# A transformer layer on one core: projections put ahead of the score maxima, the first loads in token halves, one norm on GpSimd

## The chip, the cores and the metric

The kernel runs on one core of one Trainium2 chip. The metric is the time of one execution on the device, in microseconds (us); several runs of the kernel before gave a median of 543.76 us, from 542.32 to 543.96. The engines are named as in the profile: PE is TensorE, PEld its weight loads, DVE VectorE, ACT ScalarE, POOL GpSimd and SP SyncE, which issues most of the DMAs. An ending q (SPq, ACTq) is the engine's queue of issues.

## The reference

One transformer layer with modulation by a condition vector, for 2 sequences of 1024 tokens, 256 features, 16 heads of 16 features, and a hidden layer of 1024:

```
xn = layernorm(x) * ln1_w + ln1_b
shift_a, scale_a = split(t_emb @ wt_attn + bt_attn)
xn = xn * (1 + scale_a) + shift_a
q, k, v = heads(xn @ wq + bq), heads(xn @ wk + bk), heads(xn @ wv + bv)
attn = softmax(q @ k.T / sqrt(16))
x = x + merge(attn @ v) @ wo + bo
xn = modulated layernorm of x with ln2_w, ln2_b, wt_ffn, bt_ffn
x = x + gelu(xn @ w1 + b1) @ w2 + b2
```

All in float32.

## The kernel before, in words

Each engine has its own list of instructions, written out by hand; semaphores order the engines among each other. The 2048 tokens are 16 tiles of 128, in four groups `tg` of four tiles; groups 0 and 1 are the first sequence. The 32 heads of both sequences are handled as 16 pairs `p`, four pairs to a block `k` of 128 features (blocks 0 and 1 belong to the first sequence).

**Pieces.** The work beside the scores is cut into pieces, each with a name: ("T", tg, c) transposes the normalised group tg, feature half c, and ScalarE evicts it to `xn_t` with the modulation as scale and bias. ("Q", k, h) and ("K", k, h) project block k for token half h; each has two pieces, one for each feature half, and ScalarE adds the bias while it evicts them to one of three buffers of `full`. Each is then split in a high and a low part in `parts` (`split`): VectorE does so for block 0, GpSimd for the later blocks. ("V", tg, h) projects the values of two token tiles. "turn" transposes the row maxima of a pair, "out" the weighted values. In the profile, line 534 is T, 544 is Q and K, 555 is V, 562 is turn, 723 evicts T, 729 evicts Q and K, 733 evicts V, 871 and 873 are VectorE's split and 437 and 439 GpSimd's.

**Stack.** `load_head` (line 348) copies the parts of one head by three DMAs (three products of high and low parts) from `parts` into one of four slots of `stack`, two heads to a slot, 48 rows each. The first four pairs are loaded in the head: SP issues 21 of the 24, ScalarE the three of the second head of pair 0. They wait for four splits (`full_split`), so for both token halves. A row of ones under the keys (GpSimd's memset, line 430) makes room for the row of the maxima, which SP stores into the stack (`store_max`, line 390).

**Steps.** After the head (`head_work`), a loop runs over s = -13 to 127. Unit s + 13 computes four tiles of scores for the maxima (`score_max`, line 636), VectorE reduces each from PSUM (line 896). Step s + 2 computes four tiles of scores once more, transposed and with the maxima subtracted (`score_exp`, line 648), ScalarE takes their exponentials (line 751), and step s weighs the values with them (`weigh_values`, line 665). So s = -13 to -3, the ramp, has maxima alone; exponentials begin with s = -2. Side pieces (`side_work`) are given to steps by `spread`, two to a step in the ramp; there the function `sequence` puts the first piece of a step between its second and third maximum and the rest at the end (`split_side`).

**Banks.** `plan` walks through all pieces in TensorE's order with fixed costs and gives each the one of seven PSUM banks that comes free first; the eighth holds the weighted values. The result is fixed when the program is built. The head's small products use banks 4, 5 and 6 by number.

**Head.** VectorE computes moments and variances of the groups (823, 826), ScalarE the square root (714), VectorE the reciprocal and the normalised tiles `xhat` (838), which has room for one sequence; groups 2 and 3 follow late in the head. `columns` copies vectors that TensorE transposed, `modulation` makes scale and shift from the condition. `zero_sums` are products with zeros into the eighth bank, which give TensorE something to do.

Of the kernel before, what the change touches and what calls it, by code (L numbers as in the profile page):

```python
# [22 lines left out]
def layer_program(nc, x, cond, ln1_w, ln1_b, ln2_w, ln2_b, wq, bq, wk, bk, wv, bv, wo, bo,  # L23
# [4 lines left out]
    HD = D // H  # L28
# [26 lines left out]
    with ExitStack() as ctx:  # L55
# [114 lines left out]
        def block_items(k):  # L170
            return [(side, k, tgl) for tgl in range(2) for side in "QK"]

        head_work = (pieces(("T", 0, 0), ("T", 0, 1)) + pieces(*block_items(0)[:2]) +
                     pieces(("T", 1, 0), ("T", 1, 1)) + pieces(*block_items(0)[2:]) +
                     pieces(("V", 0, 0), ("V", 0, 1), ("V", 1, 0)))
# [47 lines left out]
        def split_side(s):  # L223

            return s < -AHEAD and bool(side_work[s])

        def sequence(s):
# [4 lines left out]
            for couple in range(4):  # L232
                if couple == PV_AT and s >= 0:
                    line.append("PV")
                if couple == W_AT and not split_side(s):
                    line.append("W")
                if couple == 2 and split_side(s):
                    line.append("W0")
# [6 lines left out]
            if W_AT == 4 or split_side(s):  # L245
                line.append("W")
# [5 lines left out]
        def plan():  # L252
# [24 lines left out]
            for piece in head_work:  # L277
                visit(piece, 0.9)
            for s in range(-LEAD, STEPS):
                unit, step = s + LEAD, s + AHEAD  # L280
                for token in sequence(s):
                    if token == "PV":
                        clock["pe"] += 1.0
                    elif token == "W":
                        for piece in side_work[s][1 if split_side(s) else 0:]:
                            visit(piece, 0.9 if piece[0] in "QKVO" else 0.5)
                    elif token == "W0":
                        for piece in side_work[s][:1]:
                            visit(piece, 0.9)
# [58 lines left out]
        def load_head(engine, p, h):  # L348
# [3 lines left out]
            for t, (q_part, k_part) in enumerate(TERMS):  # L352
                row = ROWS * h + t * HD
                engine.dma_start(stack[row:row + HD, slot:slot + 2, :].bitcast(F32),
                                 parts[p0:p0 + HD, q_part:3 + k_part:2 + k_part - q_part, :].bitcast(F32)
                                 ).then_inc(stack_in[p % SLOTS], 16)

# [4 lines left out]
        LOADS = 2 * len(TERMS) * 16  # L362
# [4 lines left out]
        def _(sp):  # L367
# [51 lines left out]
        def _(pool):  # L419
# [21 lines left out]
            def split_block(k):  # L441

                for p in range(PER_BLOCK * (k - 1), PER_BLOCK * k):
                    pool.wait_ge(stack_in[p % SLOTS], LOADS * (p // SLOTS + 1))
# [45 lines left out]
        def _(pe):  # L490
# [31 lines left out]
            def side_piece(kind, *rest):  # L522
# [147 lines left out]
            for piece in head_work:  # L670
                if piece == ("V", 0, 0, 0):
# [5 lines left out]
            for s in range(-LEAD, STEPS):  # L677
                unit, step = s + LEAD, s + AHEAD
                maxima, scores = unit < STEPS, 0 <= step < STEPS
                if maxima and unit % TB == 0:  # L680
                    p = unit // TB
                    pe.wait_ge(stack_in[p % SLOTS], LOADS * (p // SLOTS + 1))
# [3 lines left out]
                for token in sequence(s):  # L686
                    if token == "PV":
                        weigh_values(s)
                    elif token == "W":
                        for piece in side_work[s][1 if split_side(s) else 0:]:  # L690
                            side_piece(*piece)
                    elif token == "W0":
                        for piece in side_work[s][:1]:
# [12 lines left out]
        def _(act):  # L706
# [109 lines left out]
        def _(dve):  # L816
            nc.vector.memset(eps_col[:, :], EPS).then_inc(stats_step, 1)
            nc.vector.memset(out_t[:, :], 0.0).then_inc(zeros_made, 1)

            def stats(tg):  # L820
                dve.wait_ge(x_in[tg], 16)
                for t in range(4 * tg, 4 * tg + 4):
                    nc.vector.bn_stats(bn[:, t, :], x_sb[:, t, :]).then_inc(stats_step, 1)
                dve.wait_ge(stats_step, 1 + 4 * (tg + 1))
# [4 lines left out]
            def normalise(tg):  # L829
                dve.wait_ge(std_ready, tg + 1)  # L830
                tiles = slice(4 * tg, 4 * tg + 4)
                nc.vector.reciprocal(rstd[:, tiles], std[:, tiles]).then_inc(rstd_ready, 1)
                dve.wait_ge(rstd_ready, tg + 1)
                if tg >= 2:

                    dve.wait_ge(act_psum, place["T", tg - 2, DC - 1])
                for t in range(4 * tg, 4 * tg + 4):
# [178 lines left out]
```

## Time and profile before

| | us |
|---|---|
| median of the runs | 543.76 |
| profiled execution | 544.22 |
| its span, first to last instruction | 542.4 |
| TensorE busy | 522.0 |
| VectorE busy | 409.1 |
| ScalarE busy | 338.4 |
| GpSimd busy | 83.9 |

The time of an execution is a little longer than the span, which ends with the last instruction. The busy times are those of the whole span and add up stages that have different limits. The mean granted clock of TensorE was 0.978 of full speed.

### The profile page before, as it was taken

Reading aid. Unit: us, or ns where it says so; the run is one execution under the profiler, and the core shown is the slowest. Engines: PE = TensorE matmul, PEld = TensorE weight load, DVE = VectorE, ACT = ScalarE, POOL = GpSimd, SP = SyncE. Lnnn points to the kernel's source line nnn. Section 1 sums busy time; section 2 is a strip of 40 time slices with the busy share of each in tenths; the row PEclk is TensorE's granted clock in tenths of the full one; section 3 lists DMA queues with packets and bytes.
Section 4 is the critical chain, followed back from the end, with each engine's and each line's share of the span. In section 5 each row is a group of like instructions: output and inputs, shape, how many; then the busy total and the mean of one; then the engine's idle time right before and its main releaser. Section 6 shows DMA issues by size and latency. Waiting matters only on the chain.

```text
span 542.4 us, 7826 instructions
## 1 busy us (share of the span) xinstructions
PE 522.0 (96%) x2876; PEld 247.8 (46%) x2876; DVE 409.1 (75%) x770; ACT 338.4 (62%) x624; POOL 83.9 (15%) x82
## 2 busy tenths in 40 slices
PE   7879999999999999999999999999999999999996
PEld 4353543333333333333334443334333368778885
DVE  5546988999998789999878999999992048445270
ACT  1321347877877778788777777888788861514141
POOL 0500980000001250000121003720000001500000
PEclk9787988999999999999999999999999999999999
DMA  8078300404314041340404132240000000010011
GB/s 276 16 117 160 141 2 1 59 2 58 45 17 59 2 57 20 43 59 1 60 1 60 15 46 30 31 60 1 2 2 1 1 2 0 1 39 23 17 40 39
DMA packets 12093, 21.75 MB, mean 40 GB/s; under 512 B 2164, under 2 KB 8728, under 8 KB 11544
## 3 DMA queue, kind: packets, MB, share of 16 engines
q1 hardware_dynamic: 11120, 19.82, 21.8%
q10 hardware_dynamic: 936, 1.44, 0.8%
q8 instruction: 23, 0.38, 0.3%
q14 instruction: 14, 0.11, 0.1%
HBM read 6.44 MB, written 2.10 MB: 16 GB/s over the span
## 4 chain that ended last, share of the span: by engine, by line
PE 89%; DVE 5%; ACT 4%; issue 1%; DVEq 0%; ACTq 0%
PE psum L665 23%; PE psum L636 20%; PE psum L628 16%; PE psum L648 12%; PE psum L544 7%; PE psum L555 3%; DVE neg_half L896 3%; PE psum L586 3%; ACT probs L751 2%; PE psum L568 2%; ACT out_t L791 1%; PE psum L594 1%; PE psum L575 1%; PE psum L496 1%; PE psum L562 1%
## 5 line engine op out<-in xcount | busy, mean ns | idle before, releaser
L896 DVE TENSOR_REDUCE neg_half<-psum 128x1 f32<-128x512 f32 x512 | 321.1, 683 | 38.8 <-PE psum L636 35.2
L751 ACT ACTIVATE probs<-psum 128x512 f32<-128x512 f32 x512 | 269.1, 604 | 73.8 <-PE psum L648 73.6
L648 PE MATMUL psum<-stack 49*128 49x512 f32 x512 | 185.9, 454 | 1.4
L636 PE MATMUL psum<-stack 48*128 48x512 f32 x512 | 174.1, 449 | 5.5 <-issue 3.1
L636 PEld LDWEIGHTS psum<-stack 48*128 48x128 f32 x512 | 80.2, 187 | 149.9 <-ACT probs L751 72.9
L665 PE MATMUL psum<-probs,v_sb 128*17 128x512 f32 x1024 | 136.4, 605 | 0.3 <-ACT probs L751 0.2
L648 PEld LDWEIGHTS psum<-stack 49*128 49x128 f32 x512 | 79.3, 186 | 35.6 <-ACT probs L751 29.2
L628 PE MATMUL psum<-xn_of,w_high 128*128 128x512 f32 x128 | 41.4, 404 | 1.2 <-DVE x_sb L931 1.2
L966 DVE CAST stack<-hid_full 128x512 fp32r<-128x512 f32 x32 | 14.7, 461 | 36.6 <-ACT hid_full L759 36.5
L437 POOL CAST parts<-full 128x512 fp32r<-128x512 f32 x12 | 7.3, 610 | 219.8 <-ACT full L729 186.9
L759 ACT ACTIVATE hid_full<-psum,cols 128x512 f32<-128x512 f32 x32 | 21.7, 689 | 29.6 <-PE psum L628 29.6
L628 PE MATMUL psum<-stack,w_high 128*128 128x512 f32 x128 | 39.6, 390 | 0.0
L665 PEld LDWEIGHTS psum<-probs,v_sb 128*17 128x17 f32 x1024 | 17.0, 95 | 38.2 <-ACT probs L751 22.1
L628 PEld LDWEIGHTS psum<-xn_of,w_high 128*128 128x128 f32 x128 | 23.4, 188 | 6.9 <-DVE x_sb L931 1.6
L628 PEld LDWEIGHTS psum<-stack,w_high 128*128 128x128 f32 x128 | 23.9, 188 | 5.0
L628 PE MATMUL psum<-xn_of,w_low 128*128 128x512 f32 x64 | 25.3, 395 | 0.0
L628 PE MATMUL psum<-stack,w_low 128*128 128x512 f32 x64 | 24.9, 389 | 0.0
L544 PE MATMUL psum<-xn_t,wq_sb 128*128 128x512 f32 x32 | 20.6, 743 | 4.4 <-ACT xn_t L723 4.4
L729 ACT ACTIVATE full<-psum,cols 128x512 f32<-128x512 f32 x16 | 11.0, 688 | 21.3 <-PE psum L544 21.0
L918 DVE RECIPROCAL rsum<-psum 128x16 f32<-128x16 f32 x16 | 4.0, 249 | 26.8 <-PE psum L568 26.8
L746 ACT ACTIVATE mlp_out_t<-psum,cols 128x512 f32<-128x512 f32 x8 | 5.5, 687 | 28.5 <-PE psum L628 28.5
L968 DVE TENSOR_TENSOR stack<-hid_full,stack 128x512 fp32r<-128x512 f32 x32 | 22.4, 702 | 1.1
(79 smaller groups left out, 355.5 us busy)
## 6 DMA issues: line engine op xcount, KB each, us to landing
stack<-parts SPq DMA_DIRECT2D x93, 128.0 KB, 4.4
w_sb<-in_L_cond_w SPq DMA_DIRECT2D x2, 1024.0 KB, 7.4
out_dram<-x_sb SPq DMA_DIRECT2D x8, 256.0 KB, 2.2
x_sb<-in_x SPq DMA_DIRECT2D x3, 512.0 KB, 7.3
x_sb<-in_x ACTq DMA_DIRECT2D x1, 512.0 KB, 3.5
attn<-in_L_cond_wt_attn ACTq DMA_DIRECT2D x1, 512.0 KB, 6.6
attn<-in_L_cond_wt_ffn SPq DMA_DIRECT2D x1, 512.0 KB, 8.0
stack<-neg_max_t SPq DMA_DIRECT2D x32, 4.0 KB
```

Of the source, the lines that this page charges most:

```text
L544: mm = nc.tensor.matmul(to, (wq_sb if kind == "Q" else wk_sb)[:, piece, c * P:(c + 1) * P], xn_t[:, piece, tokens], start=(piece == 0), st ...
L555: last = nc.tensor.matmul(to[:, piece * D:(piece + 1) * D], xn_t[:, k, token:token + P], wv_sb[:, k, :], start=(k == 0), stop=(k == DC - 1))
L586: last = nc.tensor.matmul(to[:, piece * D:(piece + 1) * D], attn_t[:, tg % 2, k, at:at + P], wo_sb[:, k, :], start=(k == 0), stop=(k == DC ...
L628: mm = nc.tensor.matmul(to, w[a], act[b], start=first and i == 0, stop=last and i == 2)
L636: nc.tensor.matmul(psum[:, bank["M", unit, side, h], :], stack_side(p, h, KS, 0)[:, qc * P:(qc + 1) * P], stack_side(p, h, KS, 1)[:, side ...
L648: nc.tensor.matmul(psum[:, bank["E", step, j], :], stack_side(p, h, KS + 1, 1)[:, kc * P:(kc + 1) * P], queries[:, half, :, :], start=True ...
L665: last = nc.tensor.matmul(psum[32 * j:32 * j + VW, PV_BANK, :], v_sb[:, b, kc, c * (H // DC) + head + j % 2, :], probs[:, step % PROBS, j, :],
L751: nc.scalar.activation(probs[:, step % PROBS, j, :], psum[:, bank["E", step, j], :], ACT.Exp, scale=SCALE).then_inc(act_done, 1)
L759: nc.scalar.activation(hid_full[:, n % 4, :], psum[:, bank["H", tg, f], :], ACT.Gelu, bias=cols[:, B1 + f:B1 + f + 1]).then_inc(hid_full_r ...
L896: nc.vector.tensor_reduce(neg_half[:, p % 2, side, TB * h + qc:TB * h + qc + 1], psum[:, bank["M", unit, side, h], :], axis=AX_X, op=ALU.m ...
L966: nc.vector.tensor_copy(hid_high[:, f, :], hid_full[:, n % 4, :]).then_inc(hid_high_ready, 1)
L968: nc.vector.tensor_tensor(hid_low[:, f, :], hid_full[:, n % 4, :], hid_high[:, f, :], ALU.subtract).then_inc(hid_ready, 1)
```

## The change

Head: ScalarE's evictions of T no longer wait for the second block of columns; VectorE does the first modulation ahead of group 1's variances. TensorE runs two products with zeros ahead of the first projection, and the projections of Q and K alternate by feature half, so that the first pieces want only the first eviction of T. All V items of the first sequence and the projections of block 1's first token half are now in the head, ahead of the maxima; the second modulation of TensorE stands just ahead of the latter. The planner keeps the head's pieces off bank 4 (and the first two off 5 and 6) and reckons 0.4 for each in place of 0.9.

Loads: pair 0 is loaded in two token halves, the first after two splits, the second after four; SP issues the loads of the other three pairs only when pair 0 has landed. ScalarE issues the second half of pair 0's second head ahead of its eviction of ("V", 1, 0). The ones are set at the start, half by VectorE and half by GpSimd.

Norm: groups 2 and 3 are normalised on GpSimd in place of VectorE, which only makes the reciprocals.

Ramp: the first pieces are Q of block 1's second token half, then T and V of group 2; from step -7 on K of that block, then T and V of group 3. All pieces of a step stand behind its maxima.

```diff
-        head_work = (pieces(("T", 0, 0), ("T", 0, 1)) + pieces(*block_items(0)[:2]) +
-                     pieces(("T", 1, 0), ("T", 1, 1)) + pieces(*block_items(0)[2:]) +
-                     pieces(("V", 0, 0), ("V", 0, 1), ("V", 1, 0)))
+        def projections(k, tgl):
+            return [(side, k, tgl, i) for i in range(PIECES["Q"]) for side in "QK"]
+
+        head_work = (pieces(("T", 0, 0), ("T", 0, 1)) + projections(0, 0) +
+                     pieces(("T", 1, 0), ("T", 1, 1), ("V", 0, 0)) + projections(0, 1) +
+                     pieces(("V", 0, 1), ("V", 1, 0), ("V", 1, 1)) + projections(1, 0))
...
-        spread(-LEAD, 2, pieces(("V", 1, 1), *block_items(1)))
-        spread(-LEAD + 5, 2, pieces(*[("T", tg, c) for tg in (2, 3) for c in range(DC)]))
-        spread(-LEAD + 7, 2, pieces(*[("V", tg, pr) for tg in (2, 3) for pr in range(2)]))
+        spread(-LEAD, 2, pieces(("Q", 1, 1), ("T", 2, 0), ("T", 2, 1), ("V", 2, 0), ("V", 2, 1)))
+        spread(-LEAD + 6, 2, pieces(("K", 1, 1), ("T", 3, 0), ("T", 3, 1), ("V", 3, 0), ("V", 3, 1)))
...
-            def visit(piece, cost):
+            def visit(piece, cost, banks=range(8)):
...
-                    n = min(free, key=lambda m: free[m])
+                    n = min((m for m in free if m in banks), key=lambda m: free[m])
...
-            for piece in head_work:
-                visit(piece, 0.9)
+            for n, piece in enumerate(head_work):
+                visit(piece, 0.4, range(4) if n < DC else (0, 1, 2, 3, 5, 6))
...
-        def load_head(engine, p, h):
+        def load_head(engine, p, h, tokens=slice(0, S)):
...
+        def ones_row(engine, h):
+            base = ROWS * h + 32
+            engine.memset(stack[base:base + 32, 1::2, :].bitcast(F32), 1.0).then_inc(ones_made, 1)
...
+            sp.wait_ge(full_split, 2)
+            for h in range(2):
+                load_head(sp, 0, h, HALVES[0])
+
             sp.wait_ge(full_split, 4)
-            for p, h in ((0, 0), (1, 0), (1, 1), (2, 0), (2, 1), (3, 0), (3, 1)):
-                load_head(sp, p, h)
+            load_head(sp, 0, 0, HALVES[1])
+            sp.wait_ge(*loaded(0))
+            for p in range(1, SLOTS):
+                for h in range(2):
+                    load_head(sp, p, h)
...
             pool.wait_ge(v_ones_made, 1)
+            ones_row(nc.gpsimd, 1)
+            pool.wait_ge(ones_made, 2)
+
             pool.wait_ge(xhat_ready, TB)
-            key_sides = stack[:, :, :].bitcast(F32)
-            for base in (32, 96):
-                nc.gpsimd.memset(key_sides[base:base + 32, 1::2, :], 1.0).then_inc(ones_made, 1)
-            pool.wait_ge(ones_made, 2)
+            for tg in (2, 3):
+                pool.wait_ge(rstd_ready, tg + 1)
+                pool.wait_ge(act_psum, place["T", tg - 2, DC - 1])
+                normalise1(nc.gpsimd, tg)
...
+                    pe.wait_ge(*finished(("T", 2 * b + tgl, piece)))
                     if piece == 0:
-                        pe.wait_ge(*finished(("T", 2 * b + tgl, DC - 1)))
                         pe.wait_ge(wqk_in, 32)
...
             for piece in head_work:
-                if piece == ("V", 0, 0, 0):
+                if piece == ("Q", 0, 0, 0):
+                    zero_sums(2)
+                    pe.wait_ge(cols_ready, 2)
+                    pe.wait_ge(mod_step, 5)
+                if piece == ("Q", 1, 0, 0):
                     modulation(1)
                 side_piece(*piece)
...
             deviation(0)
-            deviation(1)
             act.wait_ge(mod_step, 5)
-            act.wait_ge(cols_ready, 2)
-            act.wait_ge(v_ones_made, 1)
             for item in closed_in(head_work, "scalar"):
+                if item == ("T", 0, 1):
+                    deviation(1)
+                if item == ("Q", 0, 0):
+                    act.wait_ge(cols_ready, 2)
                 if item == ("V", 0, 0):
+                    act.wait_ge(v_ones_made, 1)
+                if item == ("V", 1, 0):
+                    act.wait_ge(ones_made, 2)
+                    act.wait_ge(full_split, 4)
+                    load_head(act, 0, 1, HALVES[1])
+                if item == ("Q", 1, 0):
                     deviation(2)
                     deviation(3)
                     nc.scalar.activation(std[:, NT:NT + 1], eps_col[:, 0:1], ACT.Exp)
-                    act.wait_ge(ones_made, 2)
-                    act.wait_ge(full_split, 4)
-                    load_head(act, 0, 1)
                 read_bank(item)
...
+            ones_row(nc.vector, 0)
...
             columns(0, NFIRST, 4, 1)
-            stats(0)
+            moments(0)
+            variances(0)
             normalise(0)
-            stats(1)
+            moments(1)
             modulation(0)
+            variances(1)
+            columns(NFIRST, NCOLS, 6, 2)
             normalise(1)
-            columns(NFIRST, NCOLS, 6, 2)
-            stats(2)
-            for item in block_items(0)[:2]:
+            for item in block_items(0):
                 split(item)
-            stats(3)
-            for item in block_items(0)[2:]:
-                split(item)
+            for tg in (2, 3):
+                moments(tg)
+                variances(tg)
             modulation(1)
-            normalise(2)
-            normalise(3)
+            for tg in (2, 3):
+                deviations(tg)
```

`moments`, `variances`, `deviations` and `normalise1` are the halves of the functions `stats` and `normalise` of before; `loaded(p)` gives the semaphore and the count that stand for a loaded pair.

## Rows read from the trace of the kernel before

**Rows 1.** The page, part 4: the last chain, shares of the span by engine.

```profile
PE 89%; DVE 5%; ACT 4%; issue 1%; DVEq 0%; ACTq 0%
```

**Rows 2.** The chain in order of time, 0 to 100: start us, us, what.

```profile
13.48 1.45 ACT xn_t L723 x2
...
14.98 6.06 PE psum L544 x8
...
23.14 3.70 PE psum L544 x8
...
26.84 1.68 PE psum L511 x16
...
28.52 5.29 PE psum L555 x24
...
36.90 0.79 PE psum L636 x2
...
37.69 2.00 PE psum L555 x4
...
50.50 0.43 PE psum L636 x2
...
50.93 1.05 PE psum L544 x2
...
56.92 7.27 DVE neg_half L896 x12
...
73.22 0.43 PE psum L636
...
78.62 1.84 PE psum L665 x8
...
91.55 0.98 PE psum L665 x8
...
94.17 0.98 PE psum L665 x8
```

**Rows 3.** Windows: us; busy PE, PEld, DVE, ACT, POOL; clock; DMA; GB/s.

```profile
12.00:14.00 2.00, 0.00 (x0) 0.00 (x0) 2.00 (x8) 0.52 (x1) 0.57 (x1) 0.73 0.99 342
...
40.00:43.00 3.00, 3.00 (x8) 1.46 (x6) 1.29 (x2) 0.54 (x1) 0.00 (x0) 0.50 0.82 134
...
76.00:78.00 2.00, 2.00 (x8) 0.89 (x8) 2.00 (x5) 1.91 (x5) 2.00 (x1) 0.94 0.00 0
...
78.00:80.00 2.00, 2.00 (x10) 0.26 (x9) 1.76 (x3) 1.06 (x2) 1.41 (x1) 0.50 0.00 0
```

**Rows 4.** Timeline, 0 to 30: start us, us, instruction [idle before, releaser].

```profile
0.93 0.48 DVE L818 MEMSET out_t<- 128x512 f32 x1
...
5.49 0.17 DVE L865 COPY cols<-psum 128x12 f32<-128x12 f32 x1 [4.08 <-PE psum L502]
...
10.70 1.09 PE L534 MATMUL psum<-ident,attn 128*128 128x128 f32 x8
...
11.00 0.13 DVE L847 TENSOR_TENSOR t_mod<-psum,cols 128x8 f32<-128x8 f32 x1
...
28.06 0.69 DVE L873 TENSOR_TENSOR parts<-full,parts 128x512 fp32r<-128x512 f32 x1
```

**Rows 5.** SP's queue: loads and row stores (timeline), and line 354's landing times.

```profile
28.85 20.76 SPq L354 DMA_DIRECT2D stack<-parts  x21
...
DMA to landing us min/median/max: 3.5/4.3/6.5
...
67.10 1.43 SPq L390 DMA_DIRECT2D stack<-neg_max_t  x2
```

**Rows 6.** Timeline of GpSimd: a split of block 1, and eight normalised tiles.

```profile
53.36 0.61 POOL L437 CAST parts<-full 128x512 fp32r<-128x512 f32 x1 [32.87 <-DMA stack<-parts]
...
54.06 1.27 POOL L439 TENSOR_TENSOR parts<-full,parts 128x512 fp32r<-128x512 f32 x1
...
335.81 9.65 POOL L359 TENSOR_SCALAR xn_t<-x_sb,mean_var,rstd 128x256 f32<-128x256 f32 x8
```

More of the change, by code:

```diff
@@ L221, in layer_program @@
         READ = {"M": 0.6, "E": 0.48, "turn": 0.3, "out": 0.8}
-        def split_side(s):
-            return s < -AHEAD and bool(side_work[s])
         def sequence(s):
@@ L234, in sequence @@
                     line.append("PV")
-                if couple == W_AT and not split_side(s):
+                if couple == W_AT:
                     line.append("W")
-                if couple == 2 and split_side(s):
-                    line.append("W0")
                 if maxima:
@@ L244, in sequence @@
                 line.append("PV")
-            if W_AT == 4 or split_side(s):
+            if W_AT == 4:
                 line.append("W")
@@ L284, in plan @@
                     elif token == "W":
-                        for piece in side_work[s][1 if split_side(s) else 0:]:
+                        for piece in side_work[s]:
                             visit(piece, 0.9 if piece[0] in "QKVO" else 0.5)
-                    elif token == "W0":
-                        for piece in side_work[s][:1]:
-                            visit(piece, 0.9)
                     else:
@@ L353, in load_head, with normalise1 @@
                 row = ROWS * h + t * HD
-                engine.dma_start(stack[row:row + HD, slot:slot + 2, :].bitcast(F32),
-                                 parts[p0:p0 + HD, q_part:3 + k_part:2 + k_part - q_part, :].bitcast(F32)
+                engine.dma_start(stack[row:row + HD, slot:slot + 2, tokens].bitcast(F32),
+                                 parts[p0:p0 + HD, q_part:3 + k_part:2 + k_part - q_part, tokens].bitcast(F32)
                                  ).then_inc(stack_in[p % SLOTS], 16)
+        def ones_row(engine, h):
+            base = ROWS * h + 32
+            engine.memset(stack[base:base + 32, 1::2, :].bitcast(F32), 1.0).then_inc(ones_made, 1)
+        def normalise1(engine, tg):
+            for t in range(4 * tg, 4 * tg + 4):
+                engine.tensor_scalar(xhat[:, t % TB, :], x_sb[:, t, :], mean_var[:, t, 0:1],
+                                     rstd[:, t:t + 1], ALU.subtract, ALU.mult).then_inc(xhat_ready, 1)
         def normalise2(engine, t):
@@ L360, in normalise2, with loaded @@
                                  rstd[:, t:t + 1], ALU.subtract, ALU.mult).then_inc(xhat2_ready, 1)
-        LOADS = 2 * len(TERMS) * 16
+        HALVES = (slice(0, S // 2), slice(S // 2, S))
+        def loaded(p):
+            loads = 2 * len(TERMS) * 16
+            return stack_in[p % SLOTS], loads * (p // SLOTS + 1) + (loads if p % SLOTS == 0 else 0)
         block = ctx.enter_context(nc.Block())
@@ L443, in split_block @@
                 for p in range(PER_BLOCK * (k - 1), PER_BLOCK * k):
-                    pool.wait_ge(stack_in[p % SLOTS], LOADS * (p // SLOTS + 1))
+                    pool.wait_ge(*loaded(p))
                 for item in block_items(k):
@@ L681, in _ @@
                     p = unit // TB
-                    pe.wait_ge(stack_in[p % SLOTS], LOADS * (p // SLOTS + 1))
+                    pe.wait_ge(*loaded(p))
                 if scores and step % TB == 0:
@@ L689, in _ @@
                     elif token == "W":
[L690 to L693, printed above, removed]
+                        for piece in side_work[s]:
                             side_piece(*piece)
@@ L818, in _, with moments @@
             nc.vector.memset(out_t[:, :], 0.0).then_inc(zeros_made, 1)
-            def stats(tg):
+            ones_row(nc.vector, 0)
+            def moments(tg):
                 dve.wait_ge(x_in[tg], 16)
@@ L823, in stats, with variances @@
                     nc.vector.bn_stats(bn[:, t, :], x_sb[:, t, :]).then_inc(stats_step, 1)
+            def variances(tg):
                 dve.wait_ge(stats_step, 1 + 4 * (tg + 1))
@@ L827, in stats, with deviations @@
                 last.then_inc(var_ready, 1)
-            def normalise(tg):
+            def deviations(tg):
                 dve.wait_ge(std_ready, tg + 1)
@@ L832, in normalise @@
                 nc.vector.reciprocal(rstd[:, tiles], std[:, tiles]).then_inc(rstd_ready, 1)
+            def normalise(tg):
+                deviations(tg)
                 dve.wait_ge(rstd_ready, tg + 1)
-                if tg >= 2:
-                    dve.wait_ge(act_psum, place["T", tg - 2, DC - 1])
-                for t in range(4 * tg, 4 * tg + 4):
-                    nc.vector.tensor_scalar(xhat[:, t % TB, :], x_sb[:, t, :], mean_var[:, t, 0:1],
-                                            rstd[:, t:t + 1], ALU.subtract, ALU.mult).then_inc(xhat_ready, 1)
+                normalise1(nc.vector, tg)
             t_mod_v = t_mod[:, :, :].rearrange("p (l s c) b -> p l s c b", l=2, s=2)
```

1 line of the change is left out of this document (added).

## The prediction

> **What bounds the kernel now.** I read the page first: TensorE is busy for 96% of the span, and the chain that ended last runs through it for 89% [rows 1]. A share cannot tell the stages apart, so I took the chain in order of time next [rows 2]. From about 87 us on it repeats every 2.62 us (the value products at 91.55 and 94.17), one step of 128. The change touches none of that steady part, so only what lies ahead of the first value product, at 78.62, can be won, apart from side effects.
>
> Three things fill those 78.62 us. In the head TensorE is paced by others: the first transposes end at 11.79 [rows 4], their eviction only begins at 13.48, the first projections run from 14.98 to 21.04, the second from 23.14, and from 28.52 + 5.29 = 33.81 on TensorE waits 3.09 us for the first pair's loads. The ramp begins with the first maximum at 36.90 and has eleven steps of maxima (four each) with projections, transposes and V pieces between them; the step that brings the first exponentials starts at 73.22. That is 36.3 us, though one stretch of it shows what VectorE needs: twelve reductions in 7.27 us, 0.606 us each, without a gap. Eleven steps of four would take 26.7 us at that pace.
>
> The windows show the third thing, TensorE's granted clock [rows 3]. It is 0.73 on average in 12 to 14, where TensorE does nothing, and 0.50, which is the lower of its two levels (1.2 of 2.4 GHz), in 40 to 43, after the 3.09 us of waiting. At the lower level two maxima and a V piece hold the chain for 0.79 + 2.00 us, at the upper one two maxima and a Q/K piece for 0.43 + 1.05 [rows 2].
>
> **The change, part by part.** I call a step by its number s: the ramp is s = -13 to -3, the first exponentials belong to s = -2.
>
> *Evictions and fillers.* The second block of columns no longer stands between ScalarE and the first transposes, and the variances of group 1 move behind the modulation, whose first instruction ran at 11.00 behind them [rows 4]. I take 0.3 us for what it no longer waits for and 0.8 for its five short instructions: 11.5. The two evictions (1.45 us) with a small Sqrt between them then end at about 13.25, against 14.93. TensorE meanwhile runs two more products with zeros, four passes. A pass costs 3.70 / 8 = 0.46 us in the second projections; so 1.85 us, from 11.79 to 13.64. They are nearly covered by the evictions. Then Q and K of the first half: 3.70 us at the upper clock level, 6.06 us as they ran before. The clock fell before after TensorE had stopped at 11.79; now it does not stop, but what it does just before, eight transposes of 128 columns, stays as light as it was. Bounds 0 and 2.36 us on top; I take 0.8, nearer to the lower because the idle time is filled. The projections end at 18.1 (before: 21.04).
>
> *Middle of the head.* Transposes 1.09, one V item (5.29 / 3 = 1.76, covering the 1.45 us of evictions), Q and K 3.70: 24.7, before 26.84. From the end of the last projection to the end of the fourth split it took 28.06 + 0.69 - 26.84 = 1.91 us [rows 2, 4]; so 26.6 instead of 28.75.
>
> *Loads of the first pair.* Before, from the first issue (28.85) to the first maximum it took 8.05 us; the loads land 3.5 to 6.5 us after issue, the queue feeds one every 20.76 / 21 = 0.99 us, and others follow them at once [rows 5]. Now half of the data goes out after the second split (about 20.0; six issues of at most 0.99 and 4.3 to land: 30.3), and the rest in three issues on each of two queues from 26.6, with nothing behind it. Bounds: 3.5 us (one load, unloaded) and 8.05. I take 5.2, between, since half of the bytes remain: 31.8.
>
> *Work moved ahead.* TensorE goes on after 24.7: three V items 5.29, the second modulation 1.68, Q and K of block 1 3.70: 35.4. Even loads of 8.05 us (34.7) are covered. So the start of the maxima moves only from 36.90 to 35.4: TensorE, not the loads, is late next. But one V item and two Q/K items have left the ramp, 5.46 us at the upper level; there they ran at the lower one for most of it.
>
> *The ramp.* TensorE's need: 44 maxima at 0.215 (0.43 a pair) 9.5, two Q/K items 3.7, four transposes of half of 1.09 2.2, four V items 7.0: 22.4 us, below VectorE's 26.7. So VectorE becomes the bound. I count reductions up to the first value product, 11 steps, two more and the two tiles before it in its own step, in round numbers 52: 31.5 us. Beside these: 0.35 until the first is ready, 0.6 for joining the halves and copying the turn, about 0.7 where two pieces in one step (0.86 + 1.76 to 2.0) exceed VectorE's 2.42. Sum 33.1. The first value product comes at 35.4 + 33.1 = 68.5 instead of 78.62: 10.1 us earlier.
>
> *GpSimd's norm.* Eight of these take 9.65 us on GpSimd [rows 6]. It starts after the second modulation (31.7), VectorE's five small instructions and a reciprocal (1.1 in all), at 32.8, and has the first four at 37.6; TensorE wants them at the end of step -12, 35.4 + 0.86 + 1.85 + 0.86 = 39.0. Slack 1.4 us; if it is late, everything behind on TensorE waits one for one. Behind the wait on GpSimd's own list stand only the splits of block 1, which wait for the loads anyway. ScalarE's new wait, for the fourth split (26.6), and its three issues hold two evictions of V and the Sqrt of groups 2 and 3 until about 29.6; with some 1.8 us for these the Sqrt still comes ahead of 32.8.
>
> *The queue of SP.* The other three pairs, 18 loads, are issued only when the first has landed: 31.8 + 18 x 0.99 = 49.6, landed at about 53.5, as before (GpSimd's first cast waited for them until 53.36 [rows 6]). That cast and its subtraction (0.61 + 1.27 us) free a buffer of `full` for the eighth projection, which now reaches ScalarE some 17 us after the first maximum, at 52.4. ScalarE would wait up to 3 us, with two transposes and a V behind it. VectorE has reductions in stock by then, so I take 0.5 us; bounds 0 and 1.2. The row of maxima is stored from about 58.7 (two issues in 1.43 [rows 5]) and wanted at 61.7; with a landing as that of loads, 3.5 to 4.3, up to 1.0 late, with VectorE's stock as cover again; taken as 0.
>
> *Ones on VectorE.* 512 elements took 0.48 us, so 4096 take 3.84, from 1.41 to 5.25, under the 5.49 at which the first columns were copied [rows 4]. Taken as 0; bounds 0 and 0.4. By the Trainium skill ("VectorE: DVE Perf Modes", section "Zero memsets can be issued as uint32 (trn2)") a memset takes one cycle per element; an estimate from that page's 0.96 GHz is 4.27 us, 0.2 us past the copy. The row is faster than the rule, and the sum would be 0.2 us worse by it.
>
> **The sum.** 10.1 - 0.5 = 9.6 us. The profiled execution took 544.22 us around a span of 542.4; so 534.6, and as it lies 0.46 us above the median of the runs, I forecast 534.2 in that currency. Its own range: the head's clock from 0 to 2.36 (-0.8, +1.6), the late parts up to 2.2 instead of 0.5 (+1.7, -0.5): 532.9 to 537.5.
>
> **Rivals.** *Clock lost in the ramp.* The steps -9, -8 and -3 carry maxima alone, TensorE has 0.86 us of work in VectorE's 2.42. If the clock falls there, the pieces of the following steps take twice as long. For it: in 76 to 78, after a stretch of maxima and scores alone, the clock fell while TensorE was busy all of the time, and was 0.50 in 78 to 80 [rows 3]. Against it: V pieces lie on both sides, and VectorE's stock covers a part. Price: four maxima and two pieces take twice 2.79 us at the lower level and twice 1.48 at the upper, 2.6 more a step; a stretch of some 10 us, as the one after 36.90, holds 1.8 such steps, 4.7 us: 538.9. The Trainium skill ("TensorE: Matmul & The Clock Gate", section "Part 1: The HAM clock gate") says that the clock follows how busy TensorE was: by it these steps are a risk, and 76 to 78, TensorE busy throughout, should not have been; the trace does not follow the rule there.
>
> *The early work is not ready in time* (the change doesn't do what it says). GpSimd's four normalised tiles, or the first loads, come later than I count, by as much as four more tiles (4.8) less the slack of 1.4: 3.4 us, 537.6. For: each takes GpSimd 9.65 / 8 = 1.21 us, and the first waits for the end of a chain of four engines. Against: that chain is short.
>
> *Another assignment of PSUM banks, slower.* The planner's costs in the head change (0.4 for 0.9) and so do the banks allowed, so every later tile may stand in another bank. If in the 128 steps TensorE then waits for a reader in each, 0.075 us per step eats the 9.6 us; from there it decides, and at 0.1 us it gives 534.2 + 12.8 = 547. For: TensorE's steps already end on readers. Against: the costs that set the rhythm of a step are untouched, and seven banks go round whatever the start.
>
> *Better than forecast.* The four steps from 78.62 to 91.55 took 12.93 us where 4 x 2.62 = 10.5 is the pace, 2.4 us for the lower clock. A start without it: 531.8.
>
> **How the numbers follow.** Forecast 0.62 (with the better end), lost clock 0.17, not ready 0.12, other banks 0.06; 0.03 for several losses together that leave nothing. About 0.3%, 1.6 us, is what a measurement here can tell from no change. Faster 0.90: the first three, less a little for the far end of the second. Within 0.3%: 0.04. Slower: 0.06. The range reaches from 530.5 (the forecast's low end 532.9, less the 2.4) to 539, past the prices of the two milder rivals; it leaves out the banks and the worst of the clock.
>
> **What would show it.** Right: the fourth split near 26.6, the first maximum at 34.5 to 36, reductions on VectorE almost without a gap from there, the first value product near 68.5, the steady step still 2.62. Wrong: a clock of 0.50 between 45 and 60; the transposes of step -12 waiting for GpSimd; a first maximum that waits for loads; a steady step other than 2.62, which would make the forecast worthless, as all of it lies ahead of the first value product.

## The result, and the profile after

The changed kernel took 534.16 us (median of 4 runs, 533.63 to 537.25) beside 543.86 for the kernel before on the same chip (542.32 to 544.34): a ratio of 0.9844, with a 95% interval of 0.981 to 0.9877 (the ratios in this document are estimates from all runs, not quotients of two medians). The forecast was 534.2. Runs of one kernel spread by 2 to 4 us, so that the two agree to 0.04 us is chance; what the interval confirms is a gain of 6.7 to 10.3 us. The profiled execution took 533.8 us around a span of 532.0, 10.4 us less than that of before.

The page's part 4 shows the chain that ended last, shares of the span by engine.

```profile
PE 86%; ACT 4%; DVE 3%; SPq 3%; DMA 1%; issue 1%; POOL 0%; ACTq 0%; DVEq 0%; POOLq 0%
```

TensorE still leads, but SP's queue has 3% of it now, and it had none before [rows 1]. Where it stands is seen in the chain in order of time, 0 to 100 (start us, us, what; line numbers are those of the changed kernel: 350 loads, 460 and 462 GpSimd's split, 754 and 748 ScalarE's evictions of Q/K and T, 567 Q and K, 557 T, 578 V, 659 maxima, 928 reductions, 688 value products).

```profile
13.52 3.43 PE psum L567 x8
...
19.56 3.43 PE psum L567 x8
...
26.67 2.72 DMA stack<-parts
29.41 0.58 SPq L350
...
44.27 1.26 SPq L350
...
45.58 3.90 DMA stack<-parts
...
49.72 0.62 POOL parts L460
...
50.42 1.29 POOL parts L462
...
51.79 0.70 ACT full L754
52.53 0.67 PE psum L557 x4
...
55.00 1.79 PE psum L578 x8
...
59.85 4.28 DVE neg_half L928 x7
...
66.47 1.84 PE psum L688 x8
...
83.72 0.98 PE psum L688 x8
```

Read it against [rows 2]. The first projections start at 13.52 instead of 14.98 and take 3.43 us instead of 6.06. The first pair has landed at 29.39; the other pairs follow it out of SP's queue until 49.48; their landing lets GpSimd split, which frees a buffer of `full` at 51.71, and ScalarE takes it at 51.79 for the last half of K of block 1. The first value product comes at 66.47 instead of 78.62, a lead of 12.15 us. The sixth comes at 83.72 instead of 94.17: 10.45 us are left, about what the whole execution won. So 1.7 us are lost between the first and the sixth. From the sixth value product to the end of the span it took 448.2 us, within 0.1 us, in the kernel before, in the changed kernel and in every run below: what these kernels differ by stands ahead of the sixth value product.

Does the load chain set the pace, since the chain of waits runs through it? The timeline of the engines answers (start us, us, instruction, [idle before, releaser]).

```profile
2.32 3.47 DVE L357 MEMSET stack<- 32x4096 f32 x1 [0.91 <-issue]
5.83 0.17 DVE L896 COPY cols<-psum 128x12 f32<-128x12 f32 x1
...
11.64 1.88 PE L519 MATMUL psum<-out_t 128*128 128x512 f32 x4
...
24.42 0.69 DVE L904 TENSOR_TENSOR parts<-full,parts 128x512 fp32r<-128x512 f32 x1
...
31.10 9.67 POOL L361 TENSOR_SCALAR attn<-x_sb,mean_var,rstd 128x256 f32<-128x256 f32 x8 [25.57 <-DVE rstd L865]
...
33.32 0.73 PE L659 MATMUL psum<-stack 48*128 48x512 f32 x4
...
33.86 17.23 DVE L928 TENSOR_REDUCE neg_half<-psum 128x1 f32<-128x512 f32 x28 [2.98 <-PE psum L659]
...
33.99 1.98 PE L567 MATMUL psum<-xn_t,wq_sb 128*128 128x512 f32 x4
...
35.90 0.73 PE L659 MATMUL psum<-stack 48*128 48x512 f32 x4
...
47.56 3.46 PE L567 MATMUL psum<-xn_t,wk_sb 128*128 128x512 f32 x4
...
51.48 2.48 DVE L928 TENSOR_REDUCE neg_half<-psum 128x1 f32<-128x512 f32 x4 [0.39 <-PE psum L659]
...
51.79 0.69 ACT L754 ACTIVATE full<-psum,cols 128x512 f32<-128x512 f32 x1 [7.81 <-POOL parts L462]
...
57.25 11.05 DVE L928 TENSOR_REDUCE neg_half<-psum 128x1 f32<-128x512 f32 x18 [0.48 <-PE psum L659]
```

VectorE reduces from 33.86 to 68.30 and stands idle for 0.39 and 0.48 us in all of it. So whatever held ScalarE for 7.81 us, less than 0.9 us of it reached the pace. Most of the 7.81 us was not the load chain either: K of block 1's second half was only projected from 47.56 to about 51.0, and the buffer came free 0.7 us later. VectorE is the bound; the load chain runs level with it and shows in a chain of waits because it comes last by a hair.

The three rows from 33.32 to 35.90 show another thing. Four maxima and two Q pieces, all maxima first, take TensorE 2.58 us. Before, with a piece between two pairs of maxima, the same work took twice 0.43 + 1.05, so 2.96 us, also at the upper clock level ([rows 2], 50.50 and 50.93). VectorE needs 2.42 us for four reductions.

The windows show where the 1.7 us went (us; busy PE, PEld, DVE, ACT, POOL; granted clock; DMA; GB/s).

```profile
12.00:14.00 2.00, 2.00 (x6) 0.95 (x5) 1.29 (x7) 1.40 (x3) 0.00 (x0) 1.00 0.96 333
40.00:43.00 3.00, 3.00 (x16) 2.08 (x14) 3.00 (x6) 0.59 (x1) 0.77 (x1) 1.00 0.94 134
...
48.00:50.00 2.00, 2.00 (x3) 0.73 (x3) 2.00 (x5) 0.00 (x0) 0.28 (x1) 0.50 0.57 168
...
66.00:76.00 10.00, 10.00 (x42) 3.02 (x40) 7.28 (x12) 5.03 (x10) 9.73 (x3) 0.50 0.00 1
```

The clock no longer falls in 12 to 14 or in 40 to 43, where [rows 3] had 0.73 and 0.50. It falls in 48 to 50, behind the two steps of maxima alone, while K is projected (3.46 us, where Q took 1.98 at 33.99), and again for all of 66 to 76: 0.50, the lower level of 1.2 GHz, with TensorE busy for 10.00 of 10.00 us. Before, that second stretch was shorter (about 77.8 to 84.6).

### The profile page after: what moved, and what is told of

The parts are those of the page before. It is cut to its first block, busy times and chain, and to the rows that moved or that the text cites. A ratio compares the mean times of both kernels' runs of the same rounds, so it can differ in the third digit from the quotient of the medians.

```text
span 532.0 us, 7841 instructions
## 1 busy us (share of the span) xinstructions
PE 517.6 (97%) x2880; PEld 248.8 (47%) x2880; DVE 407.8 (77%) x763; ACT 339.2 (64%) x624; POOL 90.2 (17%) x89
## 4 chain that ended last, share of the span: by engine, by line
PE 86%; ACT 4%; DVE 3%; SPq 3%; DMA 1%; issue 1%; POOL 0%; ACTq 0%; DVEq 0%; POOLq 0%
PE psum L688 23%; PE psum L659 19%; PE psum L651 16%; PE psum L671 12%; PE psum L567 4%; SPq L350 3%; PE psum L609 3%; DVE neg_half L928 2%; ACT probs L776 2%; PE psum L591 2%; PE psum L519 2%; PE psum L578 1%; DMA stack<-parts 1%; ACT out_t L821 1%; PE psum L617 1%
## 5 line engine op out<-in xcount | busy, mean ns | idle before, releaser
L671 PE MATMUL psum<-stack 49*128 49x512 f32 x512 | 187.8, 458 | 1.3
L659 PEld LDWEIGHTS psum<-stack 48*128 48x128 f32 x512 | 81.3, 189 | 144.6 <-ACT probs L776 72.3
L671 PEld LDWEIGHTS psum<-stack 49*128 49x128 f32 x512 | 80.4, 188 | 34.2 <-ACT probs L776 27.8
L754 ACT ACTIVATE full<-psum,cols 128x512 f32<-128x512 f32 x16 | 11.0, 688 | 18.1 <-PE psum L567 9.9
```

What stands on the lines that cost most here:

```text
L659: nc.tensor.matmul(psum[:, bank["M", unit, side, h], :], stack_side(p, h, KS, 0)[:, qc * P:(qc + 1) * P], stack_side(p, h, KS, 1)[:, side ...
L671: nc.tensor.matmul(psum[:, bank["E", step, j], :], stack_side(p, h, KS + 1, 1)[:, kc * P:(kc + 1) * P], queries[:, half, :, :], start=True ...
```

## Experiments

The theory: the head won the start, VectorE's 52 reductions set the ramp, and the 0.50 clock of the ramp before had hidden that pace. Rivals: the clock alone made the ramp long (so fillers in the kernel before would win as much), or the load chain did. All ratios are to the kernel before on the same chip; on these chips it took 540.3 to 545.9 us. M is the first maximum, P the first value product in the chain of waits, P - M the ramp: 41.7 before (78.62 - 36.90), 33.15 after (66.47 - 33.32). M, P and clocks are those of each run's one profiled execution.

**Kernel before, clock held up.**

```
             pe.wait_ge(mod_step, 10)     # ahead of the maxima
+            zero_sums(3)
```

> The kernel before with three products with zeros (2.6 us) in TensorE's wait ahead of the first maximum, and nothing else. Clock theory: most of the gain of the change is that TensorE enters the ramp at the upper clock; then the ramp, from the first maximum to the first value product, falls from 41.7 us to 36 or less and the time to about 537 or below. My theory: the moved pieces and VectorE's pace count as well; the half steps of 36.90 to 47.5 fall from about 2.7 to 1.48 us, at most 4.7 us in all, so the ramp is 37 to 38 us and the time 539 to 540; the first maximum stays at 36.9. If the clock falls in spite of the zeros: 544.

547.16 us (544.52 to 550.91, 10 runs), ratio 1.0082 [1.0049, 1.0115]: slower, which no theory had. The fillers worked, the ramp didn't shorten: M 37.06, P 79.09, ramp 42.0. One window and the chain of waits of this kernel (columns as above):

```profile
38.00:48.00 10.00, 10.00 (x32) 3.79 (x32) 8.64 (x15) 1.96 (x3) 0.00 (x0) 1.00 0.85 141
```

```profile
49.62 3.95 DMA stack<-parts
...
54.50 1.27 POOL parts L439
...
55.85 0.70 ACT full L730
...
79.09 1.90 PE psum L665 x8
```

TensorE ran at 1.00 where it had run at 0.50, had projected the second half of K early, and stood still from 54.0 to 56.59: the last load landed at 53.57, and only then could GpSimd split and ScalarE evict K (55.85). Behind that stop its clock was 0.50 in 58 to 64. In the kernel before two bounds lay on each other, the clock and the load chain; taking one away showed the other. That the other runs of this kernel lie up to 6.4 us above the profiled one, and the median above that of the kernel before, is not explained by it and stays open.

**Kernel before, both taken away.** A fourth buffer of `full` makes the load chain harmless.

```
-    FULLS = 3
+    FULLS = 4
             pe.wait_ge(mod_step, 10)
+            zero_sums(3)
```

> The kernel before with three products with zeros ahead of the first maximum and four buffers of `full`. The zeros alone left the ramp at its old length, as K of block 1's second half then waited for GpSimd's split (55.85). If the load chain was a second bound at the same place as the clock, both together shorten the ramp: first value product at 74 to 75 in place of 78.6 to 79.1, time 4 us below the kernel before. If the order of the pieces alone counts: no change against the kernel with zeros.

538.09 us (7 runs), 0.9924 [0.9893, 0.9954]. M 36.74, P 74.01, ramp 37.3. Together they give 4.4 us in the ramp; the clock alone gave nothing (the buffer alone was not run). The rest of the way to 33.15 is 4.1 us. Here VectorE still waited about 0.2 us after most pairs of reductions for TensorE, which had a piece in every half step:

```profile
41.75 1.29 DVE L897 TENSOR_REDUCE neg_half<-psum 128x1 f32<-128x512 f32 x2 [0.19 <-PE psum L636]
43.23 1.29 DVE L897 TENSOR_REDUCE neg_half<-psum 128x1 f32<-128x512 f32 x2 [0.19 <-PE psum L636]
```

Whether the pieces moved into the head or the order within a step ended that is asked further down, where the moved work is put back.

**Changed kernel, load chain taken away.**

```
-    FULLS = 3
+    FULLS = 4
```

> The changed kernel with four buffers of `full` in place of three, so that K of block 1's second half no longer waits for GpSimd's first split, which waits for the loads of all four pairs. VectorE theory (52 reductions set the ramp): only VectorE's two idle moments of 0.39 and 0.48 us go, the first value product comes at 65.6 instead of 66.47, time 533.3. Load theory (the chain loads, split, K, transposes, V sets the ramp): all behind K moves up by 2 to 3 us, first value product at 63.5 to 64.5, time 531 to 532.

534.15 us (4 runs), 0.9863 [0.9824, 0.9902]. From its timeline:

```profile
11.79 3.28 PE L519 MATMUL psum<-out_t 128*128 128x512 f32 x4
...
35.70 17.23 DVE L928 TENSOR_REDUCE neg_half<-psum 128x1 f32<-128x512 f32 x28 [2.97 <-PE psum L659]
...
52.97 0.69 ACT L754 ACTIVATE full<-psum,cols 128x512 f32<-128x512 f32 x1 [7.14 <-PE psum L567]
53.50 2.48 DVE L928 TENSOR_REDUCE neg_half<-psum 128x1 f32<-128x512 f32 x4 [0.56 <-PE psum L659]
```

ScalarE waits for TensorE now, not for GpSimd, and the ramp is 32.7 (67.83 - 35.17): 0.5 us shorter. That is what the load chain costs the changed kernel by these two profiles, and what is left is VectorE's 52 x 0.606 and 1.1. The four passes of the fillers took 3.28 us here, against 1.88, and the first maximum came 1.85 us later: the clock fell in the head in spite of them.

**Fillers out.** The line `zero_sums(2)` of the change is deleted.

> The changed kernel without the two products with zeros ahead of the first projections. My theory: TensorE pauses until the first eviction (12.6), the clock falls as it did before, and the first Q and K take up to 6 us in place of 3.4: first maximum at 35 to 36 instead of 33.3, time 1.5 to 2.5 us longer (536). Rival: the fillers do nothing, as the new order leaves less than 1 us of pause: the projections start at 12.6 instead of 13.4 and the time is the same or 0.7 us less.

534.25 us (4 runs), 0.9851 [0.9794, 0.9908]; M 34.33, P 69.87. The clock was 0.50 in 12 to 15. That is 1.0 us at the first maximum between these two profiles, less than was expected, and in the total nothing that can be told from no change: the ramp was 2.4 us longer, but the sixth value product came at 84.34, only 0.6 us later.

**Whole loads.** Pair 0 waits for all four splits again, each head whole, and the other pairs are queued right behind it.

```
-            sp.wait_ge(full_split, 2)
-            for h in range(2):
-                load_head(sp, 0, h, HALVES[0])
...
-            load_head(sp, 0, 0, HALVES[1])
-            sp.wait_ge(*loaded(0))
+            load_head(sp, 0, 0)
```

> The changed kernel with pair 0 loaded whole after the fourth split, and the other pairs right behind, as before the change. My theory: TensorE's head work sets the start; loads issued at 25.1 land 8 us later, at about 33.2, so the first maximum stays within 0.6 us of 33.3 and the time within 1 us of the changed kernel's. Rival: halves and lone loads are what brings the start forward: the first maximum comes 3 us later or more, time 537 or above.

536.63 us (4 runs), 0.9888 [0.9838, 0.9938]. M 33.63, only 0.31 later: TensorE's work moved ahead covered the loads. But the last load left SP later, and ScalarE's K came at 53.16 instead of 51.79:

```profile
46.96 3.91 DMA stack<-parts
...
53.16 0.70 ACT full L749
...
69.14 1.84 PE psum L683 x8
```

The ramp is 35.5. So the halves act at the far end of the queue, not at the start, as far as these single profiles go. The median is 2.5 us above the changed kernel's and not within 1, though the intervals overlap.

**Whole loads and the fourth buffer.** The same with `FULLS = 4`, to take the far end away.

> The changed kernel with pair 0 loaded whole after the fourth split, the other pairs right behind, and four buffers of `full`. With three buffers these loads made the ramp 35.4 us in place of 33.1, though the first maximum came only 0.3 us later. If the token halves count only by way of the load chain (loads, GpSimd's split, K's buffer), four buffers bring the ramp back to 32.5 to 33.3 us and the time to 533.5 to 535. If they count in another way (VectorE's or TensorE's order, the traffic itself): ramp 35 us again, 536 to 537.

532.3 us (531.93 to 534.6, 4 runs), 0.9819 [0.9757, 0.988]. M 33.66, P 67.61, ramp 33.9 (1.6 shorter than with three buffers). K waits for TensorE only. The ramp lies between the two expectations: 1.3 us remain over the changed kernel with four buffers, so the load chain explains about half of the 2.4 us that whole loads cost there. VectorE waited 1.13 us for TensorE ahead of 52.56, with the clock at 0.50 in 48 to 52. The lowest median of all, but its interval holds the ratios of the changed kernel (0.9844 and, once more, 0.9835), so no better version is shown.

**Norm on VectorE.** Groups 2 and 3 are normalised by VectorE, ahead of its reductions.

```
-                normalise1(nc.gpsimd, tg)
...
+                normalise1(nc.vector, tg)
```

> The changed kernel with the norm of groups 2 and 3 on VectorE again. My theory: VectorE is idle for 2.98 us ahead of the first reduction, the norm takes 8 x 0.41 = 3.3 us there; the first reduction comes 0 to 0.6 us later, time within 1 us of the changed kernel's. Rival: VectorE is the bound from the head on, its relief by GpSimd is worth the whole 3.3 us: 537.

535.4 us (4 runs), 0.9864 [0.9817, 0.9911]; M 33.91, P 68.36. The first value product came 1.9 us later, the sixth 0.15 us later; in the total GpSimd's norm cannot be told from no change.

**Fillers in the ramp.** `zero_sums(1)` at the end of the steps -9, -8, -3, -2 and -1.

> The changed kernel with one product with zeros (0.86 us) at the end of each of the steps -9, -8, -3, -2 and -1, where TensorE waits for VectorE. Clock theory: the granted clock stays at the upper level from 45 to 80, the first value products follow each other every 2.62 us instead of 4.08, four of them save 4 us: 530. Rival: these steps have no room, or the clock falls all the same: the zeros add 1 to 3 us, 535 to 537.

533.72 us (4 runs), 0.9847 [0.9804, 0.989]. The clock was 1.00 from 60 to 76 and the steps 2.63 us from the first value product on, but that came at 70.77: the zeros cost in the ramp what they saved behind it.

**Moved work put back, with four buffers.** V(1,1), Q(1,0) and K(1,0) go back into the ramp, two pieces a step.

```
-    pieces(("V", 0, 1), ("V", 1, 0), ("V", 1, 1)) + projections(1, 0))
+    pieces(("V", 0, 1), ("V", 1, 0)))
...
+    spread(-LEAD, 2, pieces(("V", 1, 1), ("Q", 1, 0), ("K", 1, 0), ("Q", 1, 1), ...
```

> The changed kernel with four buffers of `full` and with V of the first sequence's last two tiles and block 1's first Q and K back in the ramp, two pieces to a step from -13 to -3. My theory: the start of the maxima is set by TensorE's head work, so it comes at 29.5 (when pair 0 has landed) instead of 33.3; TensorE then needs 27.6 us in the ramp against VectorE's 26.7, and the first value product comes at 64 to 65.5, time 532 to 533. Rival: moving the work out of the ramp is what made the gain, TensorE is the bound again: first value product at 68 or later, 535 or above.

533.96 us (4 runs), 0.9857 [0.9817, 0.9898]. M 31.46, P 66.03, ramp 34.6, and the sixth value product at 84.08, no earlier than 83.72. The head gave 1.9 us, the ramp took back 1.4, and the rest went behind it.

```profile
32.12 3.68 PE L578 MATMUL psum<-wv_sb,xn_t 128*128 128x256 f32 x8
```

```profile
36.26 17.60 DVE L925 TENSOR_REDUCE neg_half<-psum 128x1 f32<-128x512 f32 x28 [1.82 <-PE psum L659]
```

This run speaks on the 4.1 us left open above. Both it and the changed kernel with four buffers have the new order within a step; the moved work lengthened the ramp by 1.9 us, and 1.82 of them are one wait of VectorE, behind a V item that took 3.68 us with the clock at 0.55 in 32 to 34. From 36.26 to 67.87 the timeline shows no wait of VectorE, with all of the moved work in the ramp. Against the kernel before with both bounds away, which has that work in the ramp too, the ramp is 2.7 us shorter (37.3 to 34.6). So the larger part of the 4.1 us is not the moved work, and the rival is out; it fits the shorter step of the new order (2.58 us in place of 2.96). No run changes the order alone, and the norm and the banks differ as well.

**Ramp spread evenly** (V pieces one a step down to -2, four buffers), and **the same with the work put back**.

> The changed kernel with four buffers of `full` (no wait for the loads) and the ramp's sixteen pieces spread over the steps -13 to -2, so that no step from -10 on has maxima alone until -1. My theory: VectorE is the bound of the ramp once the load chain is out of the way, so the ramp takes 52 x 0.606 + 1 = 32.5 us; with pieces in the idle steps the clock falls less between 45 and 75, and the four steps after the first value product lose less than the 4 us that they lose now: 530.5 to 532.5. Rival: pieces in the steps -3 and -2 delay the exponentials, ramp 34 us or more, time as the changed kernel's or 1 us above.

> As the run above, and with V of the first sequence's last two tiles and block 1's first Q and K back in the ramp. The first maximum comes at 29.5 to 31.5. If VectorE is the bound, starting it earlier counts in full as long as TensorE (27.7 us of work in the ramp) keeps up: first value product at 64 to 65, time 529.5 to 531.5. If TensorE is the bound again: ramp 36 us or more, 533 or above.

536.08 us (4 runs), 0.9849 [0.9823, 0.9875], and 535.39 (531.79 to 535.68, 6 runs), 0.9825 [0.9796, 0.9854]. The first missed: the clock was 0.54 from 54 to 76, and with pieces in the last steps of the ramp the exponentials came late, P 71.99. The second missed by its median; its profiled execution, one of two near 532, had M at 29.27, P at 65.46 and the sixth value product at 81.98, and lost part of its lead to a wait on VectorE that is told at the end. Neither can be told from the changed kernel.

**The changed kernel once more.**

> The changed kernel once more, beside the two below on the same chip. 533.5 to 535; ratio to the kernel before 0.983 to 0.987. The first maximum between 33.3 and 35.2, by whether the clock falls in the head.

534.97 us (534.01 to 535.54, 4 runs), 0.9835 [0.9813, 0.9857]; M 34.30, P 67.55, ramp 33.25, clock 0.50 from 66 to 79. The same kernel's first maximum moves by 1 us from one profile to another (its ramp by 0.1), so differences of that size between single profiles above are no evidence by themselves.

## Why the prediction was right, step by step

- **Evictions and fillers.** Predicted end of the first projections 18.1, measured 16.95 (13.52 + 3.43). The term of 0.8 for the clock was 0 in this execution and the projections took 3.43 us, not 3.70. The term's bounds were right: with four buffers the clock did fall there, and the first maximum came 1.85 us later.
- **Middle of the head and loads.** Fourth split 25.11 (predicted 26.6, before 28.75), pair 0 landed at 29.39 (31.8). First maximum 33.32, not 35.4. TensorE, not the loads, was late, as put: whole loads moved it by 0.31 us only. The head was mis-sized by 2.1 us in all, on the cautious side. No run takes out the earlier evictions or the alternating projections alone, so what each of them gave of the start's 3.6 us stays open.
- **The ramp.** "VectorE becomes the bound", 33.1 us and 0.5 for late parts: measured 33.15 with the load chain in it and 32.7 without it, in another profile. That VectorE is the bound holds. The reason given holds only in part. The prediction let TensorE fall below VectorE because 5.46 us of pieces leave the ramp; with that work put back VectorE still did not wait from 36.26 on. What it had no term for is the order within a step, 2.58 us in place of 2.96 for the same work on TensorE. Nor did it see how the ramp before came to be long: it read the clock from [rows 3] and forgot that the load chain stood at the same place. Holding up the clock alone won nothing, both together 4.4 us. The 12.15 us at the first value product are 3.6 from the start (36.90 to 33.32), 4.4 from the clock and the load chain (41.7 to 37.3), and 4.1 from the rest (37.3 to 33.15), of which the moved pieces are at most 1.9, as putting them back showed.
- **The queue of SP.** It was to land its last load "at about 53.5, as before"; it did at 49.48, because the first pair landed 2.4 us sooner than put, and 18 issues took 16.1 us, 0.90 each. ScalarE waited for GpSimd's split all the same, but 0.8 us and not up to 3; against the kernel with four buffers, where K came 17.8 us after the first maximum, it came 18.5 us after it. The 0.5 us was right, though the wait stayed short in part for other reasons: the buffer came sooner, and K itself was late at the lower clock.
- **GpSimd's norm.** Started at 31.10 (32.8); the transposes that need it started at 36.56, and nothing waited.
- **Ones on VectorE.** 3.47 us instead of 3.84, but it began at 2.32 and not 1.41, so the copy behind it ran at 5.83: 0.34 us late, inside the bounds of 0 and 0.4. By the Trainium skill ("VectorE: DVE Perf Modes", section "Zero memsets can be issued as uint32 (trn2)") a memset takes one cycle per element, an estimated 4.27 us; the trace is faster, and the measurement decides.
- **Behind the ramp.** The sum had the same loss there as before, 2.4 us over the first four steps. Measured: from 66.47 to the fifth product at 81.10 it took 14.63 us where four steps at 2.62 take 10.5, so 4.1 us, 1.7 more. This is the term that was missed. It took back most of the 2.1 us that the head had won beyond the forecast. That the two errors nearly cancel, 9.7 us by the medians against 9.6, is luck.
- **Rivals.** The clock did fall at the steps of maxima alone (0.50 in 48 to 50), as the first rival had it, and the K item projected there took 3.46 us instead of about 2. But it would have waited for its buffer until 51.71 anyway, so the load chain hid the clock once more, and VectorE's idle time of 0.87 us caps the price of both in the ramp; it was put at 4.7. Work not ready: it did not occur. Other banks: the steady step stayed at 2.62, so that rival is out.

Open: what decides where the clock falls behind the ramp. It lay in 66 to 78 in both profiles of the changed kernel and not there with zeros in the ramp. Most versions that kept the clock up, or began the maxima sooner, lost the time elsewhere. Two were 1.7 us ahead at the sixth value product in their profiled executions (81.98 with the ramp spread evenly and the work put back, 82.04 with whole loads and four buffers), but neither can be told from the changed kernel over all its runs. No run separates the clock from the pieces that run beside it.

## What to carry to other kernels

A slow stretch can have two bounds that lie on each other; taking one away then shows nothing (or a loss), so follow the queue, from issue to landing to split to free buffer, as well as the engines before pricing either. Read an engine's idle time between its instructions to see whether a chain through a queue sets the pace or merely ends last: of ScalarE's 7.81 us of waiting the buffer was the last 0.8, and four buffers brought the first value product forward by 0.5, counted from the first maximum. Price the order of the work as well as its amount: maxima in one run of four and pieces behind them took TensorE 2.58 us, in alternation 2.96. Before crediting the largest part of a change, put that part back; here the time with the moved work back could not be told apart. Fillers that hold TensorE's clock won nothing where the load chain stood behind them; those in the head could not be told from nothing in the total.

## What the runs showed of the hardware

- VectorE's joining of the halves, 128x16 elements from two operands, took 0.18 us in the changed kernel (54.00), but 2.24 us beside GpSimd's long subtraction. From the kernel with the ramp spread evenly and the work put back, VectorE and GpSimd:

```profile
73.55 2.24 DVE L932 TENSOR_TENSOR neg_max<-neg_half 128x16 fp32r<-128x16 f32 x1
```

```profile
71.20 4.56 POOL L490 TENSOR_TENSOR w_low<-w_sb,w_high 128x2048 fp32r<-128x2048 f32 x1
```

It ended at 75.79, when GpSimd's instruction did (75.76). In the kernel with the work put back and the ramp not spread it was 1.51 us, ending at 77.87 beside a subtraction that ended at 77.84. A reduction, with one operand and that in PSUM, was not held up that way: the two of them before it, at 72.23, took 1.29 us as elsewhere. In the steps behind the exponentials this falls on the path of the row maxima: in the first of these kernels the fifth value product, at 78.08, came 4.7 us after the fourth, not 2.6.
- A transfer of half the size landed in little more than half the time. Page, part 6 of the changed kernel (issues, KB each, median us to landing):

```profile
stack<-parts SPq DMA_DIRECT2D x90, 128.0 KB, 4.4
...
stack<-parts SPq DMA_DIRECT2D x9, 64.0 KB, 2.4
```

The small ones also stood alone in the queue, so size and queue are not told apart.
- A granted clock of 0.50 went with a TensorE busy for all of a stretch, in 66 to 76 as in [rows 3] at 78 to 80: its busy time in the profile does not tell whether the clock holds.
